# Two of the four attention heads: weighed in one VectorE operation and summed by ScalarE

### What is the reference?

```python
def _gatv2_layer(x, src, dst, Wl, bl, Wr, br, att, b):
    xl = (x @ Wl + bl).reshape(n, H, C)          # H = 4 heads, C = 128
    xr = (x @ Wr + br).reshape(n, H, C)
    s = jax.nn.leaky_relu(xl[src] + xr[dst], NEG_SLOPE)
    e = jnp.einsum('ehc,hc->eh', s, att)
    ...
```

### What was edited?

Heads 2 and 3 lie in PSUM side by side. VectorE now takes the maximum and the product for both in one operation of 256 columns without a sum (`weigh`), writing to `rows`; ScalarE sums each of the two heads over its 128 channels with a copy in place that has an accumulator. A new semaphore `weighed` gives the PSUM bank back to TensorE after that one operation. `used` is now counted by ScalarE, and `halves` by VectorE after heads 0 and 1; GpSimd waits for both before it gathers into the buffer again.

```diff
-                   vec=0, kept=ROWS // 2) as (block, s):
+                   vec=0, weighed=0, halves=0, kept=ROWS // 2) as (block, s):
...
                         pool.wait_ge(s["used"], n - ROWS + 1)
+                        pool.wait_ge(s["halves"], n - ROWS + 1)
...
-                        pe.wait_ge(s["used"], n - Z + 1)
+                        pe.wait_ge(s["weighed"], n - Z + 1)
...
                         nc.scalar.copy(lin[:, k % 2, u:u + 2, :], rows[:, at:at + 2, HC:XLW]).then_inc(s["lin"], 1)
+                        for r in range(at, at + 2):
+                            act.wait_ge(s["weighed"], n + r - at + 1)
+                            for h in range(2, H):
+                                last = nc.scalar.activation(
+                                    rows[:, r, h * C:(h + 1) * C], rows[:, r, h * C:(h + 1) * C], ACT.Copy,
+                                    accum_out=part[:, k % 2, u + r - at, h:h + 1])
+                            last.then_inc(s["used"], 1)
...
+                def weigh(z, n, low):
+                    return nc.vector.scalar_tensor_tensor(
+                        out=rows[:, n % ROWS, low:low + HALF_C], in0=z, scalar=0.0, in1=g.att[:, low:low + HALF_C],
+                        op0=ALU.max, op1=ALU.mult)
...
-                    for h in range(2, H):
-                        head(ps[:, n % Z, h * C:(h + 1) * C], n, h)
+                    weigh(ps[:, n % Z, HALF_C:HC], n, HALF_C).then_inc(s["weighed"], 1)
...
-                    head(rows[:, r, C:2 * C], n, 1).then_inc(s["used"], 1)
+                    head(rows[:, r, C:2 * C], n, 1).then_inc(s["halves"], 1)
```

### What did one profiled run look like?

One profiled execution on the slowest core, in us unless ns is written; L12 is line 12 of the kernel. 1 busy time (PEld: TensorE's weight loads), 2 busy tenths in 40 slices (PEclk: granted clock), 3 DMA queues, 4 the chain that ended last, 5 costly groups with the idle time before them and its releaser, 6 DMA issues. The chain is left out here.

```text
span 3330.2 us, 51868 instructions
## 1 busy us (share of the span) xinstructions
PE 2526.9 (76%) x12499; PEld 1552.5 (47%) x12613; DVE 2276.6 (68%) x10961; ACT 922.9 (28%) x2133; POOL 815.8 (24%) x856
## 2 busy tenths in 40 slices
PE   3775894778888787378757888888846884889898
PEld 2443782344444444166633444444424664344444
DVE  5666567868888888845686888888895548242223
ACT  2775991500000000133333000000012332333232
POOL 0000000066666564000002666666620000000000
PEclk8998897889999999699978999999977997999999
DMA  0000601388888887075425888888825542500100
GB/s 24 1 1 3 261 1 31 101 265 278 275 273 280 271 276 231 16 181 159 106 77 171 284 276 282 278 281 276 280 74 127 159 139 51 241 1 7 34 0 20
DMA packets 395806, 507.12 MB, mean 152 GB/s; under 512 B 29036, under 2 KB 331495, under 8 KB 394119
## 3 DMA queue, kind: packets, MB, share of 16 engines
q0 software_dynamic: 66560, 274.39, 24.8%
q1 hardware_dynamic: 327714, 227.61, 23.5%
q10 hardware_dynamic: 1252, 1.80, 0.2%
HBM read 409.08 MB, written 94.61 MB: 151 GB/s over the span
## 5 line engine op out<-in xcount | busy, mean ns | idle before, releaser
L939 POOL DMA_INDIRECT rows<-row_table,idx x832 | 791.4, 951 | 808.2 <-DVE rows L1033 316.2
L990 PE MATMUL z_ps<-xr,hot_ta 128*128 x2400 | 675.5, 389 | 239.1 <-DVE rows L1033 199.8
L1001 PE MATMUL z_ps<-rows,ident 128*128 128x256 f32 x1664 | 576.1, 428 | 4.8 <-issue 3.5
L990 PEld LDWEIGHTS z_ps<-xr,hot_ta 128*128 128x128 bf16 x2496 | 244.7, 98 | 532.8 <-issue 417.7
L2122 PE MATMUL dense_ps<-cnt,h 128*128 128x512 f32 (+1 forms) x1050 | 417.0, 555 | 84.8 <-ACT cnt L2080 81.1
L1033 DVE SCALAR_TENSOR_TENSOR rows<-rows,att_all 128x128 f32<-128x128 f32 x1664 | 424.6, 292 | 45.3 <-remote 27.8
L1059 DVE TENSOR_TENSOR rows<-z_ps,rows 128x256 f32<-128x256 f32 x832 | 349.8, 420 | 118.6 <-PE z_ps L1001 92.7
L1033 DVE SCALAR_TENSOR_TENSOR rows<-z_ps,att_all 128x128 f32<-128x128 f32 x1664 | 412.2, 284 | 14.8 <-issue 14.6
L1376 PE MATMUL acc_m<-xr,hot_m 128*128 x1984 | 341.4, 293 | 75.1 <-issue 52.8
L1376 PEld LDWEIGHTS acc_m<-xr,hot_m 128*128 128x128 f32 x1984 | 283.4, 195 | 139.9 <-issue 134.3
L2080 DVE CAST cnt<-counts 128x512 f32<-128x512 uint16 (+1 forms) x261 | 103.1, 397 | 330.8 <-PE dense_ps L2122 307.3
(11 more groups left out here) (398 smaller groups left out, 3113.2 us busy)
## 6 DMA issues: line engine op xcount, KB each, us to landing
xr<-kept_rows SPq DMA_DIRECT2D x124, 512.0 KB
kept_rows<-rows SPq DMA_DIRECT2D x416, 128.0 KB
spread_a<-rel_rows SPq DMA_DIRECT2D x208, 128.0 KB
counts_line<-counts SPq DMA_DIRECT2D x1, 19550.0 KB
counts<-counts_line SPq DMA_DIRECT2D x6, 3200.0 KB
rows<-row_table,idx POOLq DMA_INDIRECT x832
row_table<-xl_ring SPq DMA_DIRECT2D x50, 258.0 KB
rows<-row_table SPq DMA_DIRECT2D x32, 320.0 KB
```

The lines of the kernel that those rows point to most:

```text
L939: nc.gpsimd.indirect_dma_start(out=rows[:, u, :], out_offset=None, in_=table, in_offset=bass.IndirectOffsetOnAxis(ap=c.idx[:, n:n + 1], ax ...
L990: nc.tensor.matmul(ps[:, n % Z, :], hot, tile[:, m, 0:HC], start=m == 0, stop=False, skip_group_check=True)
L1001: nc.tensor.matmul(ps[:, n % Z, HALF_C:HC], c.ident[:, :], rows[:, n % ROWS, HALF_C:HC], start=False, stop=True, skip_group_check=True).th ...
```

### How long did it take before?

| | |
|---|---|
| Time, median of 3 runs | 3332.58 us (3328.71 to 3338.52) |
| Profiled execution: its time, its span | 3332.03 us, 3330.2 us |
| Busy over the span | PE 76%, DVE 68%, ACT 28%, POOL 24% |
| Gathers (L939), both rounds | 832; POOL idle before them 808.2 us, of which 316.2 us ended by DVE's L1033 |
| One-hot matmuls (L990) | PE idle before them 239.1 us, of which 199.8 us ended by DVE's L1033 |
| Identity matmuls (L1001) | PE idle before them 4.8 us |
| Heads 2 and 3 from PSUM (L1033) | 1664 operations, 284 ns each |
| Heads 0 and 1 from `rows` (L1033) | 1664 operations, 292 ns each |

### What did the forecast say?

The prediction took VectorE to pace the scores stage: 0.09 us less in each of 832 slots gives 75 us, of which it counted on 57, for 3275 us; range 3240 to 3338 us in 8 of 10 cases.

### What happened to the run time?

The edit hardly moved the run time (+0.36%).

| | before | after |
|---|---|---|
| Time, median of 10 runs | 3333.90 us (3328.55 to 3338.89) | 3346.30 us (3342.58 to 3349.64) |
| Profiled execution: its time, its span | 3332.03, 3330.2 us | 3344.92, 3343.0 us |
| VectorE, ScalarE busy, whole span | 2276.6, 922.9 us | 2191.2, 1474.0 us |

The ratio of after to before is 1.0036, with a 95% interval of 1.0027 to 1.0046: slower by about 12 us, where about 57 us less were forecast.

A forecast was written before the change was run, and what follows sets the result against it.

The forecast's parts named there:

- VectorE paces the scores stage: Scores stage: VectorE sets the slot's length, busy for 1.33 of 1.55 us, while GpSimd and TensorE wait for its buffers.
- Two heads at 0.42 us become one operation at 0.33, 75 us over 832 slots: VectorE, heads 2 and 3: one operation of 256 columns replaces two with accumulators, 0.09 us less per slot.
- VectorE's stalls, about 0.2 us per slot, stay as they are: VectorE in the scores stage: its waiting stays at about 0.2 us per slot, the condition for saving 75 us.
- Full DMA engines would take part of the gain: Gathers in the scores stage: DMA share rises from 0.87 to 0.92, late gathers take some gain; 57 of 75 us remain.
- ScalarE takes about 1 us per slot, which fits: ScalarE in the scores stage: two added operations of 0.27 to 0.48 us each, plus accumulator reads, fit beside 0.09 us busy.
- The way to a slower kernel that was named: Scores stage: ScalarE's four steps take 1.65 us per slot, 83 us more, 3415 us; any slower result had chance 0.13.

The follow-up runs named there:

- two matmuls: The changed kernel with two in place of three one-hot matmuls of 512 columns per slot; 3331.58 us, ratio 1.0065 to the kernel before.

### Why was the prediction wrong?

The main cause: VectorE's work did not set the length of a slot as long as gathers ran. With them the stage took 1.54 to 1.55 us per slot before and 1.55 to 1.57 after, though VectorE's own need fell from 1.29 to 1.21 us; the rest is waiting. In the changed kernel VectorE idles for 66 of 300 us, and for 57.8 of them it stands where it waits for a signal of its own, which comes in the median 1.9 us after the addition that gives it has ended. With only 14 gathers left in each round the same signal came 11 ns after the addition, and VectorE was busy for 298.94 of 300 us; the kernel before then took 3125.62 us and the changed one 3050.26, and the scores stage by itself 76 us less after the change. The change is worth its price where no gather runs, and while gathers run it is lost in longer waits.

- *VectorE paces the scores stage.* This failed, and the rest hangs on it. It was read from waits that named VectorE's heads as the releaser (316 us of GpSimd, 200 us of TensorE). VectorE itself was busy for 1.33 us of a slot of 1.55 and waited for the rest, which is no engine at its limit; a wait for VectorE was in part a wait for what VectorE waited for.
- *Two heads at 0.42 us become one operation at 0.33, 75 us over 832 slots.* Right in size: 0.33 us measured, an uninterrupted slot of 1.08 us where it was 1.18, and 76 us over the scores of the two kernels without gathers.
- *VectorE's stalls, about 0.2 us per slot, stay as they are.* This is the term that was wrong: they went from 0.22 to 0.34 us per slot, which is 0.12 x 832 = 100 us more, as much as VectorE's busy time lost. It was taken as a fixed addition to VectorE's time, without a reason; in both kernels it is what is left of a slot that stays near 1.55 us while gathers run.
- *Full DMA engines would take part of the gain.* Not the cause, as far as it was tried. With the gather cut from 2.5 to 1 KB per row the DMA share fell from 0.87 to 0.53, and but for 15 us of added clearing the time of neither kernel changed; the changed one stayed 14.8 us above the other.
- *ScalarE takes about 1 us per slot, which fits.* It took 0.74 us, and it fits: without its sums the changed kernel took 3347.71 us, 1.0042 times the kernel before, against 1.0036 with them. The way to a slower kernel that was named, ScalarE as the pace, is not what happened.

What stays open: what in a gather holds the signals up. It isn't the bytes. Which late signal makes VectorE idle in the kernel before, where its waits lie mostly in front of the addition, was not taken apart either. Nor is it settled whether GpSimd's own rate takes part in the length of a slot. It needs at least 1.25 us per gather (an instruction of 0.95 us and 0.30 us to the next), which is less than a slot but more than VectorE's 1.21 us after the change, and in both kernels half of the gathers start about 1.25 us after the one before; taking out the gathers took out this limit together with the late signals. The Trainium skill, "DMA: Bandwidth & Descriptors", section "SWDGE vs HWDGE vs iDMA", says that for transfers issued from GpSimd software on that engine computes the descriptors and writes them to rings in SBUF. The thin gather, with the same number of gathers and rows, kept the time, which does not speak against it; whether the descriptors do it no run here shows, and gathers in half the number, or issued in another way, were not tried. Last, it is not settled why the changed kernel is 12 us slower and not equal: the excess stays without ScalarE's sums (1.0042), with the thin gather and with two matmuls (1.0065). In the two profiled executions 9 us of it lie in the scores, all in the second round (647.2 us before, 655.7 after). TensorE's granted clock was a little lower there (0.96 in place of 0.99); whether that has a part in it no run shows.

### What carries over to other kernels?

Before taking time out of the engine that others are said to wait for, look at where it is idle, and compare the end of the operation that it waits for with its own next start: if the signal between them is late, the idle time is no fixed addition, and a saving can come back as more of it. An engine is the pace where it is busy nearly all the time, as VectorE is here without gathers, and not where it is merely the busiest or named most often as a releaser. A load that is high during the stops (here the DMA share) is a suspect and no more; cutting it by 40%, and then taking away its source, told the two apart.

### What did the runs show of the hardware?

- While GpSimd issues one indirect gather per slot, VectorE's signals come late, its own by up to 3.2 us in 300 us of the changed kernel and one to ScalarE and TensorE by 2.5; without the gathers VectorE's own came 11 ns after its operation, 12 at most.
- With gathers, TensorE, VectorE, ScalarE and GpSimd stand still together 39 times in 300 us in the kernel before and 24 times in the changed one, 0.6 us in the median and 1.7 at most; without them not once.
- VectorE's idle time grew as its work shrank: 0.22 us per slot with VectorE busy for 1.33, 0.34 with 1.21, at 1.54 to 1.57 us per slot in six kernels with gathers.
- ScalarE's sum of 128 columns takes 301 ns and 186 ns for reading its accumulator; they overlap, so that the two sums of a slot take 0.7 us (850.71 to 851.41 in the changed kernel).
